# The feed-forward's down product in the batch loop, with its weights as the stationary operand and the result turned back by TensorE

**Profiler page.** How to read it: one execution, slowest core, us unless ns; L and a number is a source line. 1 busy time by engine, 2 the same in 40 slices (tenths; PEclk the granted TensorE clock), 3 DMA queues, 4 the chain that set the end, 5 groups by cost and what they waited for, 6 DMA issues and landing times. The chain is left out here.

```text
span 1666.7 us, 39919 instructions
## 1 busy us (share of the span) xinstructions
PE 1544.1 (93%) x14640; PEld 1349.3 (81%) x14640; DVE 872.6 (52%) x2553; ACT 869.8 (52%) x3300; POOL 772.6 (46%) x690
## 2 busy tenths in 40 slices
PE   6799999999999999999999997688979999999990
PEld 6678888888888888888888885577969999999990
DVE  2477777777877777778777776461021121110011
ACT  1367677677777776777767763322322332333220
POOL 0134343434443434344434341507786787786235
PEclk9789999999999999999999996689989999999995
DMA  9980000000000000000000001182232333333221
GB/s 251 283 257 2 1 0 0 0 0 0 0 0 0 0 0 0 0 0 0 0 0 0 1 2 37 24 264 64 70 80 70 80 94 71 79 94 74 57 61 41
DMA packets 101304, 85.67 MB, mean 51 GB/s; under 512 B 33032, under 2 KB 94981, under 8 KB 101252
## 3 DMA queue, kind: packets, MB, share of 16 engines
q1 hardware_dynamic: 60996, 58.11, 12.2%
q0 software_dynamic: 32768, 16.63, 4.9%
q10 hardware_dynamic: 7488, 10.23, 1.9%
HBM read 40.80 MB, written 42.76 MB: 50 GB/s over the span
## 5 line engine op out<-in xcount | busy, mean ns | idle before, releaser
L1288 ACT ACTIVATE arena<-bank,arena 82x82 f32<-82x82 f32 (+1 forms) x768 | 263.6, 358 | 117.6 <-DVE arena L1069 117.6
L640 POOL TENSOR_TENSOR arena<-arena 82x492 f32<-82x492 f32 x180 | 178.6, 1005 | 241.7 <-DVE arena L1079 241.7
L1466 PE MATMUL bank<-arena 128*104 128x192 f32 x1536 | 265.2, 329 | 0.0
L1466 PEld LDWEIGHTS bank<-arena 128*104 128x104 f32 x1536 | 245.3, 170 | 15.8 <-issue 15.8
L1262 ACT ACTIVATE arena<-bank 82x492 f32<-82x492 f32 (+1 forms) x318 | 151.0, 525 | 178.3 <-PE bank L829 107.7
L1446 PE MATMUL bank<-arena 128*128 128x208 f32 (+1 forms) x1536 | 234.6, 353 | 0.0
L1446 PEld LDWEIGHTS bank<-arena 128*128 128x128 f32 (+1 forms) x1536 | 203.1, 193 | 16.8 <-issue 16.4
L1405 POOL DMA_INDIRECT arena<-slots_out,from_slot_g x128 | 187.8, 1467 | 46.2 <-issue 44.3
L627 POOL TENSOR_TENSOR arena<-arena,con 82x2 f32<-82x2 f32 x128 | 89.1, 696 | 256.9 <-DVE arena L1035 256.9
L528 POOL DMA_INDIRECT slots_in<-arena,to_slot_g x128 | 180.7, 1412 | 49.2 <-issue 47.2
L1510 DVE SCALAR_TENSOR_TENSOR arena<-arena,h 82x192 f32<-82x192 f32 x64 | 22.5, 411 | 310.2 <-DMA arena<-slots_out,from_slot_g 310.2
(11 more groups left out here) (120 smaller groups left out, 2541.9 us busy)
## 6 DMA issues: line engine op xcount, KB each, us to landing
slots_in<-arena SPq DMA_DIRECT2D x1, 9984.0 KB, 33.5
slots_out<-arena SPq DMA_DIRECT2D x1, 9984.0 KB, 64.6
arena<-slots_in SPq DMA_DIRECT2D x64, 156.0 KB
slots_out<-arena ACTq DMA_DIRECT2D x64, 156.0 KB
arena<-in_wi SPq DMA_DIRECT2D x16, 384.0 KB, 5.9
arena<-in_wo_moe SPq DMA_DIRECT2D x8, 576.0 KB, 7.6
out<-arena SPq DMA_DIRECT2D x16, 240.0 KB
arena<-in_patchesT SPq DMA_DIRECT2D x2, 1296.0 KB, 11.2
```

The source lines that it names most:

```text
L640: P.tensor_tensor(rows, rows, inv, ALU.mult).then_inc(p1_made[u], 1)
L1288: op = A(dst[:, hd, :], bank[r][0:HT, n * w:(n + 1) * w], ACT.Exp, bias=nmax1[:, t, hd:hd + 1], accum_out=sum1[:, t, hd:hd + 1])
L1466: op = mm(y_banks[e % 2][0:CT, t * D:(t + 1) * D], hidT[e % 2][:, m, t * CT:(t + 1) * CT], wo_moe_s[e][:, m, :], start=(m == 0), stop=(m = ...
```

**Starting point.**

| what | value |
|---|---|
| time, median of 3 runs | 1670.51 us (1664.18 to 1670.82) |
| the profiled execution, its own time | 1668.73 us |
| its span | 1666.7 us |
| TensorE matmul busy (PE) | 1544.1 us, 93% |
| TensorE weight load busy (PEld) | 1349.3 us, 81% |
| VectorE busy (DVE) | 872.6 us, 52% |
| ScalarE busy (ACT) | 869.8 us, 52% |
| GpSimd busy (POOL) | 772.6 us, 46% |
| in 600 to 800 us: PE, DVE, ACT, POOL busy | 198.99, 153.33, 147.31, 81.72 us |
| granted TensorE clock in 600 to 800 us | 1.00 of full speed |

**Task.**

```python
def _L0_ffn_ref(x, in_weight, in_bias, out_weight):
    xt = x.reshape(-1, in_weight.shape[1])                       # 192 wide
    h = gelu(einsum('td,hd->th', xt, in_weight) + in_bias)       # 768 wide, exact gelu
    out = einsum('th,ho->to', h, out_weight)                     # the down product, back to 192
...
h = concatenate([L0_tok(x), txt], axis=1)
h = h + L0_attn(layernorm(h))        # 6 heads
h = h + L0_ffn(layernorm(h))
h = h + L1_attn(layernorm(h))        # 12 heads, causal
h = h + L1_ffn(layernorm(h))         # 8 experts, 2 of them for each token
```

**Change tried.** The down product now holds 128 x 128 (or 128 x 64) pieces of the weights in the array, and all 164 tokens run through. Outputs 0 to 127 come from six matmuls into one part of bank 6. Outputs 128 to 191 come from six matmuls that are half as wide, three of them into the lower and three into the upper 64 partitions of another part, so that two partial sums stand one above the other. ScalarE copies both parts to SBUF, between the second and the third group of exponentials of the second attention. After the output projection of the first attention, TensorE turns 128 outputs back with two transposes, and gets the other 64 with two matmuls against a stack of two 64 x 64 identities, which also adds the partial sums. VectorE adds the result to `h` from bank 4, at the same place in its order. The product's first half now waits for the first half of the hidden activations alone. Beside this, a few semaphores are dropped or merged (the query banks share the key banks' semaphores), and VectorE in place of ScalarE makes the bfloat16 identity once.

```diff
-        + [("scores1_1", 2, 0), ("att0", 0, 5), ("ffn", 1, 6), ("proj0", 0, 7), ("x4T", 3, 5)]
+        + [("scores1_1", 2, 0), ("att0", 0, 5), ("ffnT", 1, 6), ("proj0", 0, 7), ("ffn", 1, 4), ("x4T", 3, 5)]
...
+    ffT = cut(128, 2 * T)
...
                 if runs(i, 1):
-                    b = free("ffn")
+                    b = free("ffnT")
                     have(pe, "hid_a", at)
-                    have(pe, "hid_b", at)
-                    for t in range(2):
-                        for m in range(FM):
-                            op = mm(b[0:HT, t * D:(t + 1) * D], hid[:, m, t * HT:(t + 1) * HT],
-                                    ffn_out_s[:, m, :], start=(m == 0), stop=(m == FM - 1))
-                    op.then_inc(full["ffn"], 1)
+                    for m in range(FM):
+                        if m == 3:
+                            have(pe, "hid_b", at)
+                        mm(b[:, 0:T], ffn_out_s[:, m, 0:128], hid[:, m, :], start=(m == 0), stop=False)
+                    for m in range(3):
+                        for half in range(2):
+                            op = mm(b[64 * half:64 * half + 64, T:2 * T], ffn_out_s[:, m + 3 * half, 128:D],
+                                    hid[:, m + 3 * half, :], start=False, stop=(m == 2))
+                    op.then_inc(full["ffnT"], 1)
                 if runs(i, 0):
                     have(pe, "att0", at)
                     project("proj0", att0, wo_s)
+                if runs(i, 1):
+                    have(pe, "ffnT", at)
+                    b = free("ffn")
+                    for t in range(2):
+                        tr(b[0:HT, t * D:t * D + 128], ffT[:, t * HT:(t + 1) * HT], ident)
+                        op = mm(b[0:HT, t * D + 128:(t + 1) * D], ffT[:, T + t * HT:T + (t + 1) * HT], stacked,
+                                start=True, stop=True)
+                    op.then_inc(full["ffn"], 1)
...
+            V.tensor_copy(ident_bf[:, :], ident[0:HT, 0:HT])
...
-            A(ident_bf[:, :], ident[0:HT, 0:HT], ACT.Copy).then_inc(act_setup, 1)
...
                 if runs(i, 2):
                     exps1(1, at)
+                if runs(i, 1):
+                    take("ffnT", ffT, bank_of("ffnT")[:, 0:2 * T], at)
                 if runs(i, 3):
                     take("x4T", x4T.rearrange("p c t -> p (c t)"), bank_of("x4T")[:, 0:2 * T], at)
...
+    c[p, C_STACK + p % 64] = 1.0
```

More of the change, by code:

```diff
@@ L64 @@
 C_HALF = C_BASE + 128
-C_ALL = C_HALF + 8
+C_STACK = C_HALF + 8
+C_ALL = C_STACK + 64
 USES = ([("scores0_0", 0, 0), ("probs1T_0", 3, 3), ("probs1T_1", 3, 4), ("q1", 2, 5), ("k1", 2, 6), ("probs1T_2", 3, 3), ("probs1T_3", 3, 4)]
@@ L112, in program @@
     ones = con[:, C_ONES:C_ONES + 128]
+    stacked = con[:, C_STACK:C_STACK + 64]
     mask_bf = sb("mask_bf", [HT, 4 * HT], BF16)
@@ L262, in p1_rows @@
         return p1b[:, heads, :], inv1[:, 1, heads].unsqueeze(2).to_broadcast([HT, 3, T])
-    full = {n: sem(f"{n}_in_psum") for n, _, _ in USES}
-    taken = {n: sem(f"{n}_taken") for n, _, _ in USES}
+    full = {n: sem(f"{n}_in_psum") for n, _, _ in USES if n not in ("q0", "q1")}
+    taken = {n: sem(f"{n}_taken") for n, _, _ in USES if n != "q1"}
+    for late, early in (("k0", "q0"), ("k1", "q1")):
+        full[early] = full[late]
+    taken["q1"] = taken["k1"]
     weights0_in = sem("first_attention_weights_in")
@@ L270, in program @@
     patches_in = [sem(f"patches{c}_in") for c in range(3)]
-    text_in = sem("text_in")
     zeros_out = sem("zeros_out")
@@ L274, in program @@
     vec_setup = sem("vec_setup")
-    act_setup = sem("act_setup")
     tok_full = sem("tok_full")
     tok_taken = sem("tok_taken")
-    h_emb = [sem("h_first_emb"), sem("h_emb")]
+    h_emb = [sem("h_first_emb"), sem("h_other_emb_and_text")]
     stats_made = [sem(f"stats{n + 1}_made") for n in range(4)]
@@ L289, in program @@
     p0_made = [sem(f"p0_{u}_made") for u in range(4)]
-    p1_made = [sem(f"p1_{u}_made") for u in range(6)]
+    p1_made = {u: sem(f"p1_{u}_made") for u in (0, 1, 3, 5)}
     proj_bias_added = sem("proj_bias_added")
@@ L602, in _ @@
             for b0 in range(8, B, 8):
-                load_text(b0, text_in)
+                load_text(b0, h_emb[1])
             place_patches(sp, 1)
@@ L639, in over_sum1 @@
                 rows, inv = p1_rows(u)
-                P.tensor_tensor(rows, rows, inv, ALU.mult).then_inc(p1_made[u], 1)
+                op = P.tensor_tensor(rows, rows, inv, ALU.mult)
+                if u in p1_made:
+                    op.then_inc(p1_made[u], 1)
             def body(i):
@@ L736, in _ @@
             pe.wait_ge(vec_setup, 2)
-            pe.wait_ge(act_setup, 1)
             pe.wait_ge(x_made[0], 1)
@@ L746, in _ @@
             for m in range(2):
-                q_op = rest(bank[0], wq_s, 0, x1T, 0, 2, m)
+                rest(bank[0], wq_s, 0, x1T, 0, 2, m)
                 k_op = rest(bank[1], wk_s, 0, x1T, 1, 2, m)
-            q_op.then_inc(full["q0"], 1)
             k_op.then_inc(full["k0"], 1)
@@ L819, in probs1 @@
                     b = free(f"probs1T_{u}")
-                    wait(pe, p1_made[u], at(-2))
-                    if u in (2, 4):
-                        wait(pe, p1_made[u + 1], at(-2))
+                    wait(pe, p1_made[u if u < 2 else u | 1], at(-2))
                     for j in range(6):
@@ L895, in body @@
                     for m in range(2):
-                        q_op = rest(q_bank, w_attn_s, 0, x3T, 0, 2, m)
+                        rest(q_bank, w_attn_s, 0, x3T, 0, 2, m)
                         k_op = rest(k_bank, w_attn_s, D, x3T, 1, 2, m)
-                    q_op.then_inc(full["q1"], 1)
                     k_op.then_inc(full["k1"], 1)
@@ L975, in body @@
                     for m in range(2):
-                        q_op = rest(q_bank, wq_s, 0, x1T, 0, 2, m)
+                        rest(q_bank, wq_s, 0, x1T, 0, 2, m)
                         k_op = rest(k_bank, wk_s, 0, x1T, 1, 2, m)
-                    q_op.then_inc(full["q0"], 1)
                     k_op.then_inc(full["k0"], 1)
@@ L1088, in over_sum1 @@
                 rows, inv = p1_rows(u)
-                V.tensor_tensor(rows, rows, inv, ALU.mult).then_inc(p1_made[u], 1)
+                op = V.tensor_tensor(rows, rows, inv, ALU.mult)
+                if u in p1_made:
+                    op.then_inc(p1_made[u], 1)
             def take_probs(name, dst, src, at):
@@ L1135, in body @@
                 if isinstance(i, int) and i == 3:
-                    dve.wait_ge(h_emb[1], 96)
-                    dve.wait_ge(text_in, 48 * len(TEXT_ROWS))
+                    dve.wait_ge(h_emb[1], 96 + 48 * len(TEXT_ROWS))
                 if runs(i, 0):
@@ L1150, in body @@
                     for odd in range(2):
-                        op = V.scalar_tensor_tensor(
+                        V.scalar_tensor_tensor(
                             out=q1p[:, odd, :, :],
@@ L1155, in body @@
                             in1=q_bias[:, odd, :].unsqueeze(2).to_broadcast([DH, 2, T]), op0=ALU.mult, op1=ALU.add)
-                    op.then_inc(taken["q1"], 1)
                     need(dve, "k1", at)
```

**Estimate beforehand.** TensorE was taken to bound the batch loop, but its saving would vanish into new waits: 32 rounds of 0.65 us add 21 us, with the experts' stage unchanged, giving 1691 us, 8 in 10 between 1665 and 1706 us.

**Outcome.** The edit cost 2.9% of the run time.

The changed kernel takes 1716.2 us (median of 4 runs, 1713.38 to 1718.53), against 1668.53 us for the kernel before, run again beside it. The ratio is 1.0288, with a 95% interval from 1.0259 to 1.0317: it is slower. The forecast was 1691 us, between 1665 and 1706 us; the direction came true, the size did not.

A forecast was written before the change was run, and what follows sets the result against it.

The forecast's parts named there:

- the experts' stage: After the batch loop: claimed to stay as it is, adding nothing to the change in time.
- what TensorE's work shrinks by: Batch loop, TensorE: about 0.5 us less work a round, 16 us over 32 rounds if TensorE stayed the bound.
- The half-wide matmuls: New down product: six matmuls run in pairs, about half of 1.88 us, so 0.95 us.
- the turning back: TensorE, after ScalarE's copy: two transposes and two small matmuls, about 0.7 us, from about 626.15 to 626.85 us.
- the way through ScalarE and the wait for x3: ScalarE copies only after 625.57 us; VectorE's addition moves 1.2 us later, TensorE's turning of x3 0.65 us later.
- the next scores come behind it: TensorE's order after x3: scores follow with no idle time to win back the delay, 0.65 us a round.
- that the clock stays at full speed: Batch loop: TensorE taken at the full granted clock, as profiled from 600 to 800 us; no clock cost included.
- the strongest counter-case: VectorE's chain has slack or catches up, TensorE stays the bound: 16 us saved, about 1655 us; chance of faster 0.14.

**Why the direction was right and the size wrong.**

**The main cause.** The feed-forward's result reaches VectorE 1.06 us later in each round, 5.32 us after the down product begins in place of 4.26 us. VectorE has no idle time behind that addition in which to catch up, so TensorE waits for what VectorE and ScalarE make next. The kernel before, with only this hand-over delayed (to 5.23 us) and every matmul as it was, took 1715.28 us, ratio 1.0277, against 1716.2 us, ratio 1.0288, for the change. The changed kernel's own matmuls, with the result back in time (4.36 us), took 1667.07 us, ratio 0.9998. The dropped and merged semaphores with the old product gave 1668.67 us, ratio 1.0003. So the lateness explains the whole loss, and the weights-stationary product by itself costs nothing.

**The bill.** From the down product's first start in the loop to its 31st, the kernel before took 908.3 us (77.26 to 985.59 us) and the changed one 954.8 us (76.16 to 1030.91 us): 46.4 us of the 48 us, so the experts' stage and the tail hardly matter, as forecast. Ten of these 30 rounds hold a half-clock stretch; they last 32.9 to 34.5 us in place of 31.4 us and cost 17.3 us together. The other 29.1 us are the longer round, about 1.0 us each.

**Right: what TensorE's work shrinks by.** Forecast was 0.5 us a round. With the result turned back ahead of the projection, from the product's start to the turning of x4 it was 5.36 us, 0.60 us of it a wait, so 4.76 us of work against 5.24 us before: 0.48 us. The half-wide matmuls took 1.06 us where 0.95 us was forecast, and the turning back 0.51 us (624.42 to 624.93 us) where it was 0.7 us. In the changed kernel itself this stretch took 5.00 us. The other 0.24 us went, as far as the trace shows, to two waits too short to be marked: TensorE began the attention's projection 0.06 us after VectorE's copy of the attention had ended, and the turning back 0.06 us after ScalarE's copy.

**Right: the way through ScalarE and the wait for x3, its size in part by luck.** The forecast had VectorE's addition 1.2 us later and the turning of x3 0.65 us later. The addition came 1.06 us later. The turning started 11.14 us after the product (628.38 - 617.24), where it was 10.49 us before: 0.65 us. TensorE waits there for the first two of x3's four parts, which these lines of VectorE show, the kernel before and then the changed one:

```profile
630.53 1.02 DVE L1041 TENSOR_SCALAR arena<-h,arena 82x192 f32 x2
627.30 1.02 DVE L1053 TENSOR_SCALAR arena<-h,arena 82x192 f32 x2
```

The forecast let them end at 631.35 us; they ended at 631.55 us, 0.2 us later. It had the addition 0.14 us too late and the hand-over to TensorE some 0.1 us too long (0.06 us here, 628.32 to 628.38 us). These errors cancel, which is luck.

**Wrong: "the next scores come behind it", with 0.65 us as the whole price.** The sum took x3 as the only thing that is late, and ended the chain there. Between x3 and the scores stand the logits, and their bank is the one that ScalarE still empties of the next queries. That copy stands behind the third group of exponentials, which wait for VectorE too: they began 9.36 us after the product in place of 8.30 us (626.60 - 617.24, 629.84 - 621.54). ScalarE sat idle for 3.43 us just before them, so its own extra copy didn't delay them. The copy of the queries ends 12.07 us after the product begins (629.31 - 617.24) where it was 10.98 us: 1.09 us later. In the kernel before this hand-over just isn't marked. These four lines of one of its rounds show it, ScalarE's first exponential of the third group and its copy of the queries, then TensorE's logits and scores:

```profile
629.84 0.39 ACT L1288 ACTIVATE arena<-bank,arena 82x164 f32<-82x164 f32 x1 [2.13 <-DVE arena L1069]
632.08 0.44 ACT L1332 ACTIVATE arena<-bank 96x328 f32<-96x328 f32 x1
632.67 0.72 PE L997 MATMUL bank<-arena 128*82 128x8 f32 x8
633.36 0.80 PE L777 MATMUL bank<-arena 32*82 32x164 f32 x12
```

The copy ended at 632.52 us and the logits began 0.15 us later. In the changed kernel they began 0.14 us after the copy's end (629.45 - 629.31), so the copy already released them before the change: there was no slack at all, though no wait is marked. A result 1.06 us late had to show here in full, and the scores began 12.90 us after the product in place of 11.82 us. That term was 1.08 us and not 0.65 us, and the round grew by 1.01 us (31.38 - 30.37). With the logits moved to another bank the wait before them vanished, the round fell from 31.38 to 30.83 us, and the kernel took 1686.73 us, ratio 1.0118. That is close to the forecast of 1691 us, since the forecast had in effect left this bank out; in part the closeness is luck. Without the bank the scores began only 0.48 us late (12.30 - 11.82), the round was 0.46 us longer than before and not 0.65 us, and two half-clock stretches came on top.

**Wrong: that the clock stays at full speed.** The sum took every round at the granted clock of 1.00 that the kernel before shows, and so put the clock at nothing; it cost 17.3 us. In the changed kernel it fell to 1.2 GHz in ten stretches of the loop, each beginning within 3 us of the start of the logits, right behind the two waits; in one, eight records that take 1.29 us took 2.42 us. With real matmuls in place of the two waits, and the same longer round, the clock was 1.00 from 120 to 940 us, and the kernel took 1702.26 us, 35 us more than the kernel before it was timed beside, in place of 48 us: some 12 us less. (From the first to the 31st start of the product the two traces differ by 15.2 us, 954.8 against 939.5 us.) This is the part of the loss that a count of waits doesn't show. The Trainium skill, "TensorE: Matmul & The Clock Gate", section "A second HAM failure mode: psum-queue depth-cycling", tells of a kernel in which "the PE micro-idles between MM groups frequently enough" for the clock to go back and forth; the ten stretches of this float32 loop agree with it in kind.

**Where the strongest counter-case failed.** It was that VectorE catches up and the 16 us are saved. In the kernel before VectorE is busy for only 153.33 of 200 us, but its idle time was of no use here: 1.21 us of it stood just ahead of the addition, and behind the addition it worked without a marked wait up to x3, before the change and after it. And even with the result in time (VectorE making the copy, and the turning back put ahead of the projection), TensorE's saving was used up by the 0.60 us wait for the copy, and the round was 30.40 us.

**What to carry to other kernels.**

An operand swap that makes the product cheaper but its result the wrong way round puts a copy and a second pass of TensorE into the chain; price the time at which the next engine gets the result, not TensorE's sum of work. When one engine's stream is moved by some time, walk through every hand-over behind it, also those on other engines and those of a bank (a reused PSUM bank is an edge like data), and read each one's slack from the end of the releaser to the start of the user: where it is only the hand-over itself, 0.15 us here, there is no slack, even if no wait is marked. And where a tensor-bound loop gets new short waits, leave room in the range for the clock.

**What the runs showed of the hardware.**

- The half clock came in rounds whose waits are short: with 0.81 and 0.57 us of waiting in 31.4 us it came in ten of 30 rounds, and with the old product and 0.48 and 0.56 us ten times too. A single wait of 0.60 us, at another place of the round, between the down product and its turning back, brought none in the whole loop. With the second wait removed and 0.80 us left before x3, two stretches were left.
- Fourteen transposes of the identity in place of the waits left 0.20 us of marked wait, and still seven stretches in the traced execution; seven 128 x 128 products with 112 columns in the same places left none. The mean granted clock of the whole execution was 0.942 to 0.948 in the four runs with the transposes, 0.951 or 0.952 in the four with the products, and 0.939 to 0.941 in the changed kernel. The times of the two are too close to tell apart: ratio 1.0237 (1.0214 to 1.0259) against 1.0218 (1.0199 to 1.0238). What sets this difference, the columns, the data or the remaining 0.20 us, was not separated.
- The six matmuls with 64 output partitions, issued in turns to the lower and the upper half, took 1.06 us for twelve records where the six with 128 took 1.94 us: pairs ran side by side, as the forecast's estimate of 0.95 us had assumed.
